# Two-term fp32r blocks for fifteen summed tiles, and one row one-hot per choice, in a graph network kernel

### What does this kernel compute?

```python
# L0 and L3: weighted sums over edges (fp32)
x_neigh = segment_sum(edge_w[:, None] * x[edge_src], edge_dst)
...
e1 = segment_sum(edge_val[:, None] * x[edge_col], edge_row)
out = (x - e1 * (learnable_diag + 1.0)) @ weight + bias
# L1: three GIN layers, unweighted sums;  L2: graph convolution, then top-2 of 64 experts
vals, idx = top_k(logits, 2); gates = softmax(vals)
order = argsort(idx.reshape(-1))        # each expert's rows stand together
h2 = gelu(buf @ w1 + b1) @ w2 + b2      # then added back with the gates, batch norm over the nodes
```

### What does the change do?

The last pass has 15 summed and 34 sparse tiles in place of 13 and 36, with 13 steps from one summed tile to the next in place of 15. The edge weight is split into two terms that add up to it exactly, each short enough for fp32r; VectorE writes two target one-hots, one times each term, and TensorE adds two fp32r products where there was one fp32 product. In pass 4, the two bf16 row one-hots of a choice (lane, tile) become one fp32r one-hot that holds the row's number less 3136; 66 of the 98 are made by VectorE, up to four a step, the other 32, up to two a step, by ScalarE in two activations each. The look-up of a choice's chunk offset adds halves in bf16 (64 to 8 columns) before it reduces. The list of rows takes one product a choice, from fp32r one-hots, and stands ahead of the flag and of the gate's numbers.

```diff
-WEIGHTED = {0: DENSE[1::3], 5: sorted(DENSE[1::2] + DENSE[6:7])}
+WEIGHTED = {0: DENSE[1::3], 5: sorted(DENSE[1::2] + DENSE[4::8])}
-PACE = GT * (NT - len(WEIGHTED[5])) // len(WEIGHTED[5]) - 1
+PACE = GT * (NT - len(WEIGHTED[5])) // len(WEIGHTED[5])
+STEPS[5] = max(STEPS[5], SEQ[5][-1][0] + OFFSETS[5]["N"] + 1)
-OHN = 24
-PAIRS = 6
+OHN = 12
+LISTED_BY_DVE = 66
+LISTED_AT_ONCE = {0: 4, LISTED_BY_DVE: 2}
+MIDDLE_ROW = NT * P // 2
...
+            def two_term_blocks(u, pos, b, slot):
+                m, t = pair_at(u, pos), BUILT[u][1]
+                spare = (slot - 1) % OWN
+                for j in range(1 if m == NB - 1 else 2):
+                    w = P if m == NB - 1 else 2 * P
+                    own = 2 * m + j == t // 2
+                    for targets in (HIGH5, LOW5):
+                        last = mm(bank(b, w, j * 2 * P), WXS5[slot][:, j * P:(j + 1) * P], targets[slot][:, j * 2 * P:j * 2 * P + w],
+                                  start=targets is HIGH5, stop=targets is LOW5 and not own, skip_group_check=True)
+                    for c, half in ((0, 1), (1, 0), (1, 1)) if own else ():
+                        o = (2 * c + half) * P
+                        for targets in (HIGH5, LOW5):
+                            last = mm(bank(b, P, j * 2 * P + t % 2 * P), WXS5[spare][:, c * P:(c + 1) * P], targets[spare][:, o:o + P],
+                                      start=False, stop=targets is LOW5 and c == half == 1, skip_group_check=True)
+                return last
...
-                blocks_of(u, pos, weighted_bank(u, pos), WXS, WXD, f % OWN).then_inc(s_bw, 1)
+                if BUILT[u][0] == 0:
+                    blocks_of(u, pos, weighted_bank(u, pos), WXS, WXD, f % OWN).then_inc(s_bw, 1)
+                else:
+                    two_term_blocks(u, pos, weighted_bank(u, pos), f % OWN).then_inc(s_bw, 1)
...
             for n in range(2 * NT):
                 pe.wait_ge(s_ohc, n + 1)
+                if n == LISTED_BY_DVE:
+                    pe.wait_ge(s_exp, 1)
                 c = OHC5[:, n % OHN * P:(n % OHN + 1) * P]
-                mm(bank(0, P), OHLO[:, n * P:(n + 1) * P], c, start=n == 0, stop=n == 2 * NT - 1, skip_group_check=True)
-                mm(bank(1, P), OHHI[:, n * P:(n + 1) * P], c, start=n == 0, stop=n == 2 * NT - 1, skip_group_check=True).then_inc(s_inv, 1)
+                mm(bank(0, P), OHV[:, n * P:(n + 1) * P], c, start=n == 0, stop=n == 2 * NT - 1, skip_group_check=True).then_inc(s_inv, 1)
...
+            def lane_one_hots(found):
+                for n in found:
+                    p, t = ranked_at(n), n // 2
+                    to = OHV[:, n * P:(n + 1) * P]
...
+                    S.link(fn(to, iota[:, :], ACT.Square, bias=LANE5[:, n:n + 1], scale=-1.0))
+                    fn(to, to, ACT.Relu, bias=ROWV[:, t:t + 1], scale=MINUS_ROWV[:, t:t + 1])
...
-                    v.tensor_copy(bins[:, 3, :], raw[:, BC:2 * BC]).then_inc(s_un, 1)
+                    V.link(v.tensor_scalar(bins[:, 3, :].bitcast(i32), raw[:, BC:2 * BC].bitcast(i32), -4096, None, ALU.bitwise_and))
+                    v.tensor_tensor(bins[:, 2, :], raw[:, BC:2 * BC], bins[:, 3, :], ALU.subtract).then_inc(s_un, 1)
...
-                            last = v.tensor_scalar(WXD[fw % OWN][:, j * 2 * P:(j + 1) * 2 * P], iota1, BINS5[(u - NS) % 2][:, 0, c], BINS5[(u - NS) % 2][:, 3, c],
-                                                   ALU.is_equal, ALU.mult)
+                            for targets, term in ((HIGH5, 3), (LOW5, 2)):
+                                last = v.tensor_scalar(targets[fw % OWN][:, j * 2 * P:(j + 1) * 2 * P], iota1, BINS5[(u - NS) % 2][:, 0, c],
+                                                       BINS5[(u - NS) % 2][:, term, c], ALU.is_equal, ALU.mult)
...
-                    v.tensor_scalar(OHLO[:, c], iotab, lane, lanei[:, :], ALU.is_equal, ALU.mult)
-                    v.tensor_scalar(OHHI[:, c], iotab, lane, float(n // 2), ALU.is_equal, ALU.mult)
+                    v.tensor_scalar(OHV[:, c], iotab, lane, ROWV[:, n // 2:n // 2 + 1], ALU.is_equal, ALU.mult)
...
+            def list_rows():
+                for n in range(2 * NT):
+                    if n >= OHN:
+                        dve.wait_ge(s_inv, n - OHN + 1)
+                    v.tensor_scalar(OHC5[:, n % OHN * P:(n % OHN + 1) * P], iotab, CHUNK[:, n:n + 1], None, ALU.is_equal).then_inc(s_ohc, 1)
+                dve.wait_ge(s_inv, 2 * NT)
+                v.tensor_scalar(IDXC, bank(0, P), float(MIDDLE_ROW), None, ALU.add).then_inc(s_idx, 1)
...
+            for w in (32, 16, 8):
+                V.link(v.tensor_tensor(looked[:, :, 0:w], looked[:, :, 0:w], looked[:, :, w:2 * w], ALU.add))
             for s in range(2):
-                last = v.tensor_reduce(pairs(SELC)[:, :, s], g3(LOOK[s]), AX.X, ALU.add)
+                last = v.tensor_reduce(pairs(SELC)[:, :, s], looked[:, s * NT:(s + 1) * NT, 0:8], AX.X, ALU.add)
```

More of the change, by code:

```diff
@@ L1789, in gnn @@
         UNI = [scratch(BC, i32) for _ in range(3)]
-        assert spot[0] <= NT * D
+        PAIR_AT = -(-spot[0] // 8) * 8
+        assert PAIR_AT + OWN * 10 * P <= NT * D
+        PAIRS5 = rounded("last_pass_pairs", PAIR_AT, OWN * 10 * P)
+        WXS5, HIGH5, LOW5 = ([PAIRS5[:, (i * 10 + lo) * P:(i * 10 + hi) * P] for i in range(OWN)] for lo, hi in ((0, 2), (2, 6), (6, 10)))
         OXS = [scratch(P, bf16) for _ in range(OXN)]
@@ L1864, in gnn @@
         RMUL = scratch(3 * 2 * NE)
-        OHLO, OHHI = (HH[:, n * NT * P:(n + 1) * NT * P].bitcast(bf16) for n in range(2))
-        OHC5 = pick[:, 512:512 + OHN * P // 2].bitcast(bf16)
+        ROWV, MINUS_ROWV = scratch(NT), scratch(NT)
+        OHV = rounded("row_one_hots", 0, 2 * NT * P)
+        assert 512 + OHN * P <= 2 * QW + 64
+        OHC5 = rounded("chunk_one_hots", 3 * NT * D + 4 * QW + 512, OHN * P)
         LOOK = [Hb[:, n * GW // 2:(n + 1) * GW // 2].bitcast(bf16) for n in range(2)]
@@ L2043, in earlier, with lanes_at @@
             return PREV[:, t * NE:(t + 1) * NE]
[L2045 to L2049, removed]
+        def lanes_at(g, first, end):
+            made = first
+            for step in range(DSTEPS[4], STEPS[4]):
                 known = 2 * max([RANKED[p + 1] for p in range(NT) if SEQ[4][p][0] + OFFSETS[4]["LG"] < step] + [0])
-                more_made = min(made + PAIRS, known)
+                more_made = max(made, min(made + LISTED_AT_ONCE[first], known, end))
                 if step == g:
@@ L2054, in lanes_at, with ranked_at @@
                 made = more_made
-            return range(made, 2 * NT) if g >= STEPS[4] else range(0)
+            return range(made, end) if g >= STEPS[4] else range(0)
+        def ranked_at(n):
+            return min(p for p in range(ROUNDS) if RANKED[p + 1] > n // 2)
         def total(k, p, w=D):
@@ L3001, in source_one_hots @@
                     act.wait_ge(s_bw, fw - OWN + 2)
-                    to, lanes = WXS[fw % OWN], BINS5[(u - NS) % 2]
+                    to, lanes = WXS5[fw % OWN], BINS5[(u - NS) % 2]
                 for j in range(2):
@@ L3039, in widen @@
                 fn(WIDE[:, e % XA * XW:e % XA * XW + w], AB[n % QA][:, lo:lo + w], ACT.Copy).then_inc(s_ax, 1)
+            def lane_one_hots(found):
+                for n in found:
+                    p, t = ranked_at(n), n // 2
+                    to = OHV[:, n * P:(n + 1) * P]
+                    if p < NT:
+                        act.wait_ge(s_pr, p + 1)
+                    else:
+                        act.wait_ge(s_gap, 1)
+                    S.link(fn(to, iota[:, :], ACT.Square, bias=LANE5[:, n:n + 1], scale=-1.0))
+                    fn(to, to, ACT.Relu, bias=ROWV[:, t:t + 1], scale=MINUS_ROWV[:, t:t + 1])
             def one_pass(k):
@@ L3074, in one_pass @@
                         block_one_hots(u, n)
+                    if k == 4 and g == DSTEPS[4]:
+                        act.wait_ge(s_dq, XN * (DBASE[4] + len(HELD_IN[4])))
+                    if k == 4:
+                        lane_one_hots(lanes_at(g, LISTED_BY_DVE, 2 * NT))
             for k in range(5):
                 one_pass(k)
+            lane_one_hots(lanes_at(STEPS[4], LISTED_BY_DVE, 2 * NT))
             act.wait_ge(s_gap, 1)
@@ L3418, in background @@
                         dve.wait_ge(s_dq, XN * (DBASE[4] + len(HELD_IN[4])))
-                    lane_one_hots(lanes_at(g))
+                    lane_one_hots(lanes_at(g, 0, LISTED_BY_DVE))
                     if g == 2:
@@ L3556, in route @@
                     dve.wait_ge(s_const, 3)
+                    V.link(v.tensor_scalar(ROWV, iota[:, 0:NT], float(P), lanei[:, :], ALU.mult, ALU.add))
+                    V.link(v.tensor_scalar(ROWV, ROWV, float(-MIDDLE_ROW), None, ALU.add))
+                    v.tensor_scalar(MINUS_ROWV, ROWV, -1.0, None, ALU.mult)
                     V.link(v.memset(earlier(0), 0.0))
@@ L3668, in _ @@
             V.link(last)
+            looked = Hb[:, 0:GW].bitcast(bf16).rearrange("p (n e) -> p n e", e=NE)
```

(9 more changed lines are left out.)

### Where does the old version spend its time?

The page is one execution under the profiler, slowest core; times in us unless marked ns, Lnnn a source line. Parts: engine busy times, 40 slices in busy tenths (PEclk is TensorE's granted clock), DMA queues, the critical chain, the costliest instruction groups (busy, mean ns, idle before and its releaser), DMA issues.

```text
span 4991.3 us, 83929 instructions
## 1 busy us (share of the span) xinstructions
PE 4510.9 (90%) x25611; PEld 3794.2 (76%) x25611; DVE 3691.0 (74%) x11792; ACT 2593.9 (52%) x6315; POOL 3256.5 (65%) x3281
## 2 busy tenths in 40 slices
PE   6999888889998999989998799985999878999997
PEld 4777777679997788857777588865999745888885
DVE  7888888469987799858988466677999565555554
ACT  4888888547643444535555344432555323444442
POOL 6776777767776666667666577661455455777776
PEclk9999999999998999989999899997999878999998
DMA  6444444588889888898888988875686533443443
GB/s 173 134 138 128 134 132 136 168 282 277 275 268 320 248 251 252 254 325 276 269 249 262 323 262 257 258 224 169 209 267 208 164 88 115 113 113 113 114 115 98
DMA packets 547533, 1018.20 MB, mean 204 GB/s; under 512 B 104874, under 2 KB 320168, under 8 KB 546796
## 3 DMA queue, kind: packets, MB, share of 16 engines
q0 software_dynamic: 210144, 646.68, 43.4%
q1 hardware_dynamic: 319658, 350.32, 21.6%
q10 hardware_dynamic: 17280, 15.74, 0.9%
HBM read 896.63 MB, written 117.06 MB: 203 GB/s over the span
## 4 chain that ended last, share of the span: by engine, by line
PE 45%; POOL 6%; DVE 6%; issue 5%; DMA 4%; ACT 0%; SPq 0%; ACTq 0%; DVEq 0%; POOLq 0%
PE PS L2578 15%; PE PS L2816 4%; PE PS L2549 4%; PE PS L2825 4%; PE PS L2646 4%; POOL ring L2474 4%; PE PS L2711 3%; PE PS L2556 3%; PE PS L2603 2%; PE PS L2696 1%; POOL more L2474 1%; POOL ring L2503 1%; PE PS L2834 1%; PE PS L2685 1%; DMA ring<-expert_outputs,ring 1%
## 5 line engine op out<-in xcount | busy, mean ns | idle before, releaser
L2474 POOL DMA_INDIRECT slot_rows<-planes,REC x1656 | 1591.1, 961 | 679.5 <-issue 438.0
L3039 ACT ACTIVATE wide_blocks<-HH 128x512 fp32r<-128x512 uint8 (+1 forms) x1456 | 823.5, 576 | 817.8 <-PE PS L2578 659.3
L2578 PE MATMUL PS<-plane_rows,wide_blocks 128*128 128x512 f32 x3920 | 1032.4, 411 | 20.7 <-ACT wide_blocks L3039 18.3
L2578 PEld LDWEIGHTS PS<-plane_rows,wide_blocks 128*128 128x128 f32 x3920 | 733.5, 193 | 176.9 <-ACT wide_blocks L3039 20.8
L2474 POOL DMA_INDIRECT ring<-in_x,REC x555 | 534.7, 963 | 208.8 <-issue 155.7
L2556 PE MATMUL PS<-ring,pick 128*128 128x256 f32 x2082 | 569.1, 407 | 70.8 <-DMA ring<-in_x,REC 36.2
L2474 POOL DMA_INDIRECT ring<-table,REC x486 | 463.8, 954 | 224.7 <-issue 215.6
L2556 PEld LDWEIGHTS PS<-ring,pick 128*128 128x128 f32 x2082 | 397.8, 201 | 174.2 <-DMA ring<-in_x,REC 49.8
L3004 ACT ACTIVATE HH<-iota,HH 128x128 bf16<-128x128 f32 (+1 forms) x1040 | 355.9, 391 | 265.7 <-PE PS L2603 254.2
L2646 PE MATMUL PS<-HH 128*128 128x256 f32 x2058 | 488.7, 379 | 0.0
L2494 POOL DMA_INDIRECT ring<-second_outputs,ring x120 | 233.4, 1945 | 330.5 <-PE PS L2806 243.5
(11 more groups left out here) (377 smaller groups left out, 8832.5 us busy)
## 6 DMA issues: line engine op xcount, KB each, us to landing
HH<-dense_blocks SPq DMA_DIRECT2D x728, 112.0 KB
HH<-in_L_gnn_w SPq DMA_DIRECT2D x128, 512.0 KB, 5.8
plane_rows<-planes SPq DMA_DIRECT2D x64, 768.0 KB, 8.5
planes<-HN SPq DMA_DIRECT2D x188, 256.0 KB, 4.4
slot_rows<-planes,REC POOLq DMA_INDIRECT x1656
dense_blocks<-HH SPq DMA_DIRECT2D x24, 784.0 KB
expert_outputs<-ring ACTq DMA_DIRECT2D x120, 128.0 KB
ring<-in_x,REC POOLq DMA_INDIRECT x555
```

Source lines behind the costliest of these rows:

```text
L2474: pool.indirect_dma_start(to, None, planes[k] if dense else tables[k], bass.IndirectOffsetOnAxis(ap=at_rows, axis=0)).then_inc(s_slot[slot ...
L2578: last = mm(bank(5 + n % 2, RP), WIDE[:, at_block:at_block + P], plane(0, t, RP), start=t == 0, stop=t == NT - 1)
L3039: fn(WIDE[:, e % XA * XW:e % XA * XW + w], AB[n % QA][:, lo:lo + w], ACT.Copy).then_inc(s_ax, 1)
```

### How fast was the old version?

| | us |
|---|---|
| time, median of 3 runs (4996.54 to 5000.91) | 5000.69 |
| the profiled execution's own time | 4992.99 |
| its span | 4991.3 |
| TensorE busy | 4510.9 (90%) |
| VectorE busy | 3691.0 (74%) |
| ScalarE busy | 2593.9 (52%) |
| GpSimd busy | 3256.5 (65%) |

### Did it help?

The kernel now needs 1.2% less time.

The changed kernel takes 4938.2 us (median of 4 runs, 4937.83 to 4939.27), the kernel before 4998.61 us beside it: a ratio of 0.9877, 95% interval 0.9865 to 0.9889, or 60 us less. That is faster, as forecast, by more than the range (4943 to 4985) allowed.

A forecast was written before the change was run, and what follows sets the result against it. The prediction took the last pass as balanced between GpSimd's gathers and TensorE, and VectorE as near full at pass four's end. Its sum was 5001 - 26 (last pass) - 12 (pass four's end) + 2 (list) = 4965 us, range 4943 to 4985.

The forecast's parts named there:

- the gain lies between 10 and 45 us: I take 26: Last pass: 36 fewer gathers save 45 us only if TensorE keeps pace, its work falls 10 us; 26 us taken.
- The sum of TensorE's work: Last pass: TensorE's products for summed and sparse tiles fall from 706 to 696 us, with two-term products at 0.27 us.
- VectorE's two more one-hots a step: Last pass: they add 0.8 us in a 3.8 us step; VectorE, 56% busy before, holds.
- 5016 us if they came late: Last pass, slower side: doubled one-hots reach TensorE late, 0.25 us in each of 204 steps, giving back 51 us; chance slower 0.05.
- The end of pass four: End of pass four: cheaper row one-hots and ScalarE's share take some 20 us off VectorE; 12 us shortens the path.
- The list: List of rows: one-hots from 0.16 to about 0.23 us, plus 6 us, against some 4 us saved: plus 2 us.
- The net of the routing: Pass four's end and the list together: 12 us less from VectorE's work, 2 us more from the list.

### Why the forecast direction was right and the size too small

**What made the kernel faster.** Of the 60 us, 43 come from the last pass and 17 from the routing: with the last pass changed alone the kernel took 4952.75 us, with the routing alone 4978.29 us, beside 4995.54 us for the kernel before. In the last pass GpSimd issues a gather every 1.26 us whatever TensorE has left, and two summed tiles more take 36 of 648 gathers away: 36 x 1.26 = 45 us, of which the trace shows 43.3 (815.8 us of gathers became 772.5; the rest is that a gather instruction took 960 ns on average in place of 956). The two-term fp32r blocks are what lets TensorE carry the two extra tiles. With fifteen summed tiles and the old fp32 blocks the kernel took 4996.84 us beside 4995.54 us, TensorE busy for all of a 200 us window and the gathers 1.33 us apart; with two-term blocks and the old thirteen tiles the last pass gained nothing either (4980.15 us, the routing's share). It is a joint gain: one half frees the unit that the other half loads.

**The failed step: "the gain lies between 10 and 45 us: I take 26".** The prediction had the right two bounds and split them, since TensorE was recorded as 99% busy and its sum of products fell by only 10 us. But a change in a sum of work is not a change in time where another unit sets the pace. TensorE recorded as 98 to 99% busy did not set the pace: with the low-term products of the large blocks left out, PE fell from 98% to 94% and the gathers took 773.1 us, as in the changed kernel (772.5). What bore on the question was in the trace of the kernel before already. Of the gathers of its last pass it shows:

```profile
its engine sat idle before it (us, times) until:
  issue: 261.9, 608
  PE PS L2556: 12.2, 40
who waited for it (us, times):
  PEld PS L2556: 53.3, 64
  PE PS L2556: 41.6, 40
```

All 648 gathers together waited 12 us for products, while TensorE waited 42 us for gathered rows. The term was 26 and measured 43. That is 17 of the 27 us between 4965 and 4938; by itself it would have left the time inside the range (4948). The routing, below, brought 7 us more than forecast, and the two together put the time under 4943. The last 2 us are the kernel before, which ran at 4998.61 us beside the changed one and not at 5001.

**The sum of TensorE's work** also left out the layer products of the 49 tiles, the same before and after, so it could not say how near the limit either kernel stood. It took a product with a two-term block at 0.27 us, from products of pass one; in the last pass four such products take 0.66 us from the first to the next instruction behind them (4521.05 to 4521.71 us), 0.33 us a block against 0.43 for one fp32 product. The saving is 0.1 us a block and not 0.16, and it was still enough: without it, in the kernel with fifteen fp32 tiles, the gathers waited 79 us for products and took 815.1 us.

**VectorE's two more one-hots a step.** The prediction said that VectorE holds, and gave 5016 us if they came late. It held: 75% busy, against 77% by the forecast's sum. With the low-term one-hots written twice, VectorE was 90% busy and the kernel took 4946.74 us; the gathers did not wait for products more, but in the one trace of it the gather instructions took 11.4 us more over the pass.

**The end of pass four.** The forecast was 12 us less, by 20 us of VectorE's work taken away. Counted from pass four's last gather, the list of rows starts 21.8 us earlier (60.7 to 38.9 us). Of that, 2.3 us are the halved look-up, which the forecast counted with the list, so its 12 us stand against 19.5. The work was undersized: the old pairs cost VectorE 53.5 us for 94, the new one-hots 18.3 us for 66, so 35 us went and not 20. The share of it that shortened the path was about as forecast, 19.5 of 35 against 12 of 20. What counts is VectorE's work up to the list, since one-hots that do not fit before the routing's end are made behind it: with the old pairs merely spread over more steps the routing's end came 12 us earlier and the list started 60.9 us after the gather, as before. And not all of the work taken away counts: in the 20 us from 3360 us on VectorE was 83% busy in the changed kernel against 95% before, so it was no longer the limit all the time.

**The list.** The forecast of 2 us more was a net, 6 us for costlier one-hots less 4 for the reduction and the joined lists. Measured are 4.8 us more from the list's first one-hot to the first expert gather (17.8 to 22.6 us) and 2.3 us less for the look-up ahead of it, 2.5 us net. The size was right, the way only in part: VectorE's one-hots came 0.196 us apart in place of 0.163, 3 us over 98, not 6, and the pace was TensorE's, which at half clock took 0.213 us for each fp32r product and started its last one 2.1 us after VectorE's last. The net of the routing was forecast at 10 us and came to 17.

### What carries over to other kernels?

When two units are both near full, look at which one waits: here GpSimd waited 12 us for TensorE in 816 us of gathers, so cutting gathers was worth their full 1.26 us, as long as TensorE could carry what replaced them. Test such a pair of edits apart: moving work to a unit that has no room, or making room that nobody uses, each measured as zero, and together 43 us. Where a serial engine sets the end of a stage, count its work up to the point that the next stage needs, and not to a nearer one; merely spreading it over more steps only shifted where it stood.

### What did the runs show of the hardware that was not expected?

A gather on GpSimd took 960 ns on average with VectorE 75% busy and 978 ns with VectorE 90% busy, when 390 more target one-hots of 256 columns were written over the pass. VectorE's busy share alone does not order the traces: with thirteen two-term tiles it was 68% and a gather took 969 ns. In all three the gathers that began while VectorE wrote a target one-hot were longer on average than the others, 1.001 against 0.952 us with the extra one-hots. The Trainium skill, "GPSIMD Engine Reference", section "Specifications", lists that GpSimd's interfaces to SBUF are shared with VectorE, with contention from VectorE's instructions in a 2-port mode or with two SBUF inputs. The rows agree in direction; that this sharing is the cause here was argued and not shown, since no run changed the kind of VectorE's instruction.

TensorE's granted clock stood at half for the whole list of 98 fp32r products of 128 columns, some 20 us in which TensorE was recorded as busy almost throughout (19.64 of the 20 us from 3400 on), and it fell to half 3 us into the list after extra fp32 products had raised it to 0.98. In the kernel before, the list's two bf16 products a step began at half clock too, 3.81 of 4 us busy, and were at full clock from about 5 us on, and then held it with a product pair every 0.163 us:

```profile
3420.00:3424.00 4.00, 3.81 (x36) 3.78 (x37) 4.00 (x26) 0.00 (x0) 0.00 (x0) 0.50 0.99 290
3424.00:3426.00 2.00, 2.00 (x32) 2.00 (x31) 2.00 (x14) 0.00 (x0) 0.00 (x0) 0.82 0.21 68
3426.00:3436.00 10.00, 10.00 (x133) 7.30 (x131) 9.90 (x61) 0.00 (x0) 0.00 (x0) 1.00 0.01 2
```

The Trainium skill, "TensorE: Matmul & The Clock Gate", section "What's actually happening", says that the default state is throttled and that activity releases it. By that rule the changed list should have risen to full clock as the bf16 list did; these rows do not agree, as long as the recorded busy time is taken for the activity. In the last pass fp32r and fp32 products of 256 columns ran at a granted clock of 1.00.
